# The low half of a decay product moved from ScalarE to GpSimd, with a semaphore for each half

## What was changed

ScalarE makes only the high half. GpSimd makes the low half in one instruction over all four heads, ahead of mdt. Each half has its own semaphore; TensorE waits for both, and so does VectorE before it overwrites the split `dt * A`.

```diff
--- before.py
+++ after.py
@@ -345,7 +345,8 @@
         conv_step, halo_ready, xbc_ready = sem("conv_step"), sem("halo_ready"), sem("xbc_ready")
 
         xb_full, xb_copied = sem("xb_full"), sem("xb_copied")
-        at_ready, mdt_ready, d_full, e_full, exp_done = (sem("at_ready"), sem("mdt_ready"), sem("d_full"),
+        at_hi_ready, at_lo_ready = sem("at_hi_ready"), sem("at_lo_ready")
+        mdt_ready, d_full, e_full, exp_done = (sem("mdt_ready"), sem("d_full"),
                                                          sem("e_full"), sem("exp_done"))
         ldt_ready, xw_ready, cdec_ready = sem("ldt_ready"), sem("xw_ready"), sem("cdec_ready")
         g_full, att_ready, y_full, st_full, s_updated = (sem("g_full"), sem("att_ready"), sem("y_full"),
@@ -651,7 +652,8 @@
                 reached(pe, xb_copied, i.of(CPT, c))
                 nc.tensor.transpose(bank[B_XB][:, 0:P], xbc[b][:, 0, tok], ident[:])
                 nc.tensor.transpose(bank[B_XB][:, P:2 * P], xbc[b][:, 1, tok], ident[:]).then_inc(xb_full, 1)
-                pe.wait_ge(at_ready, i.of(2 * CPT, 2 * c + 2))
+                pe.wait_ge(at_hi_ready, i.of(CPT, c + 1))
+                pe.wait_ge(at_lo_ready, i.of(CPT, c + 1))
                 reached(pe, exp_done, i.of(2 * CPT, 2 * c))
 
                 for psum, ones_in, full in ((bank[B_D], after, d_full), (bank[B_E], ones, e_full)):
@@ -913,12 +915,11 @@
 
                 act.wait_ge(dt_step, i.of(DT_STEPS, DT_STEPS))
                 reached(act, e_full, i.of(CPT, c))
-                for at, das in ((at_hi, das_hi), (at_lo, das_lo)):
-                    for h in range(H):
-                        col = c * H + h
-                        op = nc.scalar.activation(at[:, h, :], tri[:], ACT.Copy,
-                                                  scale=das[b][:, col:col + 1].bitcast(F32))
-                    op.then_inc(at_ready, 1)
+                for h in range(H):
+                    col = c * H + h
+                    op = nc.scalar.activation(at_hi[:, h, :], tri[:], ACT.Copy,
+                                              scale=das_hi[b][:, col:col + 1].bitcast(F32))
+                op.then_inc(at_hi_ready, 1)
 
             def load_exp_table(n):
 
@@ -1249,7 +1250,8 @@
                 after_step(17)
                 V.tensor_tensor(das[:], dts[b][:], neg_a[:], ALU.mult).then_inc(dt_step, 1)
                 after_step(18)
-                reached(dve, at_ready, i.of(2 * CPT, -2 * CPT))
+                reached(dve, at_hi_ready, i.of(CPT, -CPT))
+                reached(dve, at_lo_ready, i.of(CPT, -CPT))
                 V.tensor_copy(das_hi[b][:], das[:]).then_inc(dt_step, 1)
                 after_step(19)
                 V.tensor_tensor(das_lo[b][:], das[:], das_hi[b][:].bitcast(F32), ALU.subtract).then_inc(dt_step, 1)
@@ -1722,6 +1724,10 @@
             def decay_inputs(i, c, b):
 
                 pool.wait_ge(dt_step, i.of(DT_STEPS, DT_STEPS))
+                reached(pool, e_full, i.of(CPT, c))
+                G.tensor_tensor(at_lo[:], over_heads(tri[:]),
+                                over_queries(das_lo[b][:, c * H:(c + 1) * H].bitcast(F32)),
+                                ALU.mult).then_inc(at_lo_ready, 1)
                 reached(pool, ldt_ready, i.of(CPT, c))
                 G.tensor_tensor(mdt[:], over_heads(tri[:]), over_queries(dts[b][:, c * H:(c + 1) * H]),
                                 ALU.mult).then_inc(mdt_ready, 1)
```

## What the kernel has to compute

```python
a = (dt * A).reshape(B, c, Q, H).transpose(0, 1, 3, 2)
cs = jnp.cumsum(a, axis=-1)
Ldec = jnp.where(tri, jnp.exp(cs[..., :, None] - cs[..., None, :]), 0.0)
att = jnp.einsum('bchqn,bchkn->bchqk', Cc, Bc) * Ldec
Yd = jnp.einsum('bchqk,bchkp->bchqp', att, Xdt)
states = jnp.einsum('bchq,bchqn,bchqp->bchpn', dec_end, Bc, Xdt)
Yo = jnp.einsum('bchqn,bchpn,bchq->bchqp', Cc, prev, jnp.exp(cs))
```

## Baseline

| | before |
|---|---|
| median of the runs | 1130.88 us |
| profiled execution, time / span | 1131.3 us / 1129.6 us |
| mean granted TensorE clock | 0.973 |
| TensorE busy (PE) | 1044.2 us, 92% |
| VectorE (DVE) | 736.9 us, 65% |
| GpSimd (POOL) | 631.4 us, 56% |
| ScalarE (ACT) | 500.8 us, 44% |

### Profiler output for the unedited kernel

The page is one execution under the profiler, slowest core; times in us unless marked ns, Lnnn a source line. Parts: engine busy times, 40 slices in busy tenths (PEclk is TensorE's granted clock), DMA queues, the critical chain, the costliest instruction groups (busy, mean ns, idle before and its releaser), DMA issues. The chain is left out here.

```text
span 1129.6 us, 15546 instructions
## 1 busy us (share of the span) xinstructions
PE 1044.2 (92%) x5074; PEld 860.2 (76%) x5074; DVE 736.9 (65%) x1401; ACT 500.8 (44%) x913; POOL 631.4 (56%) x601
## 2 busy tenths in 40 slices
PE   5789999988739999999999999999999999999995
PEld 4678877877528888878878887887888778888884
DVE  6778877778764554587366656764666685666645
ACT  4578777776622333443223334522334442333420
POOL 6323433445633777664687766648776636876500
PEclk9899999999969999999999999999999999999998
DMA  5200111111202333673623338644334734333723
GB/s 187 95 28 29 58 56 46 48 48 65 75 10 71 107 110 110 215 261 102 208 75 112 112 121 279 225 128 161 112 112 154 276 122 167 112 112 124 267 94 121
DMA packets 68039, 138.84 MB, mean 123 GB/s; under 512 B 7680, under 2 KB 14080, under 8 KB 67840
## 3 DMA queue, kind: packets, MB, share of 16 engines
q1 hardware_dynamic: 67968, 137.95, 36.1%
HBM read 99.12 MB, written 38.80 MB: 122 GB/s over the span
## 5 line engine op out<-in xcount | busy, mean ns | idle before, releaser
L1649 POOL TENSOR_TENSOR slot_lo<-slot_raw,slot_hi 128x448 fp32r<-128x448 f32 x200 | 230.7, 1187 | 135.1 <-ACT slot_hi L991 135.1
L744 PE MATMUL bank<-hf_hi,slot_hi 128*128 128x512 f32 x700 | 273.9, 391 | 13.3 <-DVE hf_lo L1388 10.0
L744 PE MATMUL bank<-hf_hi,slot_lo 128*128 128x512 f32 x700 | 272.9, 390 | 0.0
L744 PE MATMUL bank<-hf_lo,slot_hi 128*128 128x512 f32 x700 | 272.9, 390 | 0.0
L744 PEld LDWEIGHTS bank<-hf_hi,slot_hi 128*128 128x128 f32 x700 | 131.8, 188 | 43.2 <-issue 10.3
L807 PE MATMUL bank<-dn_hi,a_hi 128*128 128x512 f32 x400 | 158.2, 395 | 4.3 <-DVE a_lo L1395 4.2
L808 PE MATMUL bank<-dn_lo,a_hi 128*128 128x512 f32 x400 | 156.3, 391 | 0.0
L809 PE MATMUL bank<-dn_hi,a_lo 128*128 128x512 f32 x400 | 156.2, 390 | 0.0
L1395 DVE TENSOR_TENSOR a_lo<-araw,a_hi 128x512 fp32r<-128x512 f32 x100 | 103.3, 1042 | 81.0 <-ACT a_hi L1043 80.8
L744 PEld LDWEIGHTS bank<-hf_lo,slot_hi 128*128 128x128 f32 x700 | 131.8, 188 | 27.2
L744 PEld LDWEIGHTS bank<-hf_hi,slot_lo 128*128 128x128 f32 x700 | 131.7, 188 | 27.3
(11 more groups left out here) (160 smaller groups left out, 1931.0 us busy)
## 6 DMA issues: line engine op xcount, KB each, us to landing
act_scratch<-prod SPq DMA_DIRECT2D x50, 512.0 KB, 2.9
araw<-act_scratch SPq DMA_DIRECT2D x100, 256.0 KB, 3.2
slot_raw<-in_w_gu SPq DMA_DIRECT2D x50, 384.0 KB, 3.8
dn_raw<-in_w_dn SPq DMA_DIRECT2D x50, 256.0 KB, 4.8
a<-in_w_gu SPq DMA_DIRECT2D x50, 128.0 KB, 3.2
xin<-in_x SPq DMA_DIRECT2D x16, 256.0 KB, 2.9
xres<-in_x SPq DMA_DIRECT2D x16, 256.0 KB, 2.6
h_scratch<-h1b SPq DMA_DIRECT2D x16, 256.0 KB, 2.0
```

The lines of the kernel that those rows point to most:

```text
L744: mm = nc.tensor.matmul(psum[:], w[slot][:, wb, k, :], h[:, xb, k, :], start=start and k == 0 and i == 0, stop=k == 1 and i == 2, skip_gro ...
L1649: G.tensor_tensor(lo[:, part], w[:, part], hi[:, part].bitcast(F32), ALU.subtract).then_inc(wt_lo, 1)
```

## On the chip

The kernel needs nearly the same time, 0.29% less.

| | before | after |
|---|---|---|
| median | 1130.88 us (1128.07 to 1131.41, 7 runs) | 1126.8 us (1125.23 to 1128.59, 7 runs) |
| ratio after / before | | 0.9971, 95% interval 0.996 to 0.9981 |
| span of the profiled execution | 1129.6 us | 1125.0 us |
| mean granted TensorE clock there | 0.973 | 0.978 |
| ScalarE / GpSimd / VectorE busy | 500.8 / 631.4 / 736.9 us | 482.7 / 653.6 / 744.2 us |

A forecast was written before the change was run, and what follows sets the result against it. The prediction took TensorE (92% busy) to bound the kernel. Gains of 3.5 us at seven later waits and 1.2 us at the first chunk, less 0.7 us at the mixer's end, made 4.0 us: 1126.9 us, range 1121.8 to 1131.2.

The forecast's parts named there:

- Only TensorE's idle time can be won, and it is the wait for the low product: TensorE, 92% busy, can win only idle time: in the mixer 18.2 us over nine waits, each ended by the last low product.
- ScalarE gets 1.17 us per chunk back, and GpSimd's product takes 1.04 us: Decay products: ScalarE sheds 1.17 us; GpSimd's 1.04 us is hidden; nine waits shrink at most 1.17 us each, 10.5 in all.
- The second GpSimd product may move the convolution taps back and eat the gain: VectorE's taps, the activations behind them and ScalarE's high product may move back by up to 1.04 us.
- 0.5 us of gain: Seven later TensorE waits, at the second chunk of steady tiles: 0.5 us gained at each, 3.5 us together.
- 1.2 us at the first chunk, where GpSimd is idle: First chunk of the mixer: a gain of 1.2 us, as GpSimd is idle there.
- 0.7 us off for the end of the mixer: End of the mixer, where GpSimd also prepares weights: 0.7 us taken off the gain.
- The rival, y_lo_b held by GpSimd's second product so that the output projection waits, in about twelve chunks: VectorE's y_lo_b held 1.04 us, TensorE's output projection waits in about twelve chunks: 1136 us; chance of slower 0.11.

## Afterwards

### Why the time came out as forecast and the reasons did not

The forecast of 1126.9 us met the measured 1126.8 us by luck: the terms of its sum failed, and about 4 us came from another place than the one it named. **The main cause of the gain is TensorE's granted clock, above all in the first 80 us, and not the shorter waits.** The kernel before with TensorE's waits filled by throwaway matmuls, and with no decay product any earlier, took 1126.77 us (ratio 0.997), as much as the change gained (0.9971). The changed kernel with such fillers took 1128.74 us (0.9979): on top of the fillers the change was worth nothing. The mean granted clock over all executions goes the same way: 0.974 before (25 runs), 0.977 in the changed kernel (7 runs), 0.981 in the filled kernel before (6 runs).

The traces put a size on both. Chunks of 128 tokens are counted from 0, and the scores of a chunk are the decay matmuls that wait for the products. Chunk 3's scores start at 96.82 us before, at 93.84 us in the filled kernel before, and at 92.88 us in the changed one. So in these single traces the clock, with no decay product earlier, gave 3.0 us up to there, and 1.0 us is left for the shorter waits.

- *Only TensorE's idle time can be won, and it is the wait for the low product.* This step failed. TensorE was the right engine, but what it loses is not only the idle time: work behind a wait can run at half clock, and the forecast put that at nothing. From 26 to 300 us the clock was at half rate for 26.2 us before and 13.5 us after (worked out from the granted clock of the profile's windows, idle time included). The way from chunk 1 to chunk 2 took 18.40 us with such a stretch and 17.13 us without. The Trainium skill, "TensorE: Matmul & The Clock Gate", section "HAM oscillation — how this bites in real kernels", tells of waits between bursts of matmuls after which the array starts again at the low rate; the stretch behind the 3.00 us wait at chunk 1 before agrees with it (0.63 us for a matmul that takes 0.40 us at full clock), but not every wait did this: behind one of 3.33 us in the changed kernel the same matmul took 0.39 us.
- *ScalarE gets 1.17 us per chunk back, and GpSimd's product takes 1.04 us.* Right: ScalarE's busy time fell by 18.1 us over 16 chunks (1.13 us each), and the product's median is 1.042 us.
- *The second GpSimd product may move the convolution taps back and eat the gain.* The mechanism was right, and its size was too small: the taps of a steady tile (one in the middle of the mixer) took 3.63 us instead of 2.85, ScalarE's wait for them rose from 1.01 to 1.75 us, and TensorE's wait fell from 1.85 to 1.53 us only. Other small waits then made the tile 0.25 us longer (33.95 us instead of 33.7), where 0.5 us of gain was put down. With the low product left out in the later tiles the taps were back at 2.85 us, a tile took 32.69 us and the kernel 1118.9 us; with the low product on GpSimd in all tiles but the first it took 1130.0 us (ratio 0.9994). So the later tiles gave nothing, and GpSimd's instruction is what took ScalarE's saving back.
- *1.2 us at the first chunk, where GpSimd is idle.* Failed: the first chunk's scores start at 45.24 us, against 45.22 before. GpSimd was idle, but VectorE was not: it was at the first taps, and the high product started at 43.93 us instead of 42.74, about as late as the low one had. The wait that brought about that much is the second chunk's, which fell from 3.00 to 1.91 us.
- *0.7 us off for the end of the mixer.* The sign was right, and the size was 1.2 us: the last two chunks took 34.54 us instead of 33.37.
- *The rival, y_lo_b held by GpSimd's second product so that the output projection waits, in about twelve chunks.* In the steady tiles it did not come: y_lo_b took 1.02 us (1.07 before) and slipped in between the two GpSimd products; the projection's first matmul came 0.4 us later in its tile (9.62 us behind the chunk's scores instead of 9.24). Near the end, between the scores of chunks 13 and 14, TensorE did wait once at the projection, with and without fillers; neither the kernel before nor its filled form has this wait:

```profile
276.52 1.04 POOL L1728 TENSOR_TENSOR at_lo<-tri,das_lo 128x512 fp32r<-128x512 f32 x1 [2.60 <-DVE das_lo L1257]
...
276.99 1.12 DVE L1303 TENSOR_TENSOR y_lo_b<-ysum,y_hi_b 128x512 fp32r<-128x512 f32 x1
...
278.21 0.47 PE L603 MATMUL bank<-wout_hi,y_hi_b 128*128 128x512 f32 x1 [0.86 <-issue]
```

The profile names no releaser for these 0.86 us, but the projection starts 0.1 us after the end of y_lo_b, which began inside GpSimd's low product. How much of it is that product's doing isn't shown.

The missing term was the clock. What was won and lost at the waits comes, by an estimate from the traces, to a loss of about 0.8 us: 1.1 us won at the second chunk, three steady tiles between chunks 3 and 9 at 0.25 us lost each, and 1.2 us lost at the end. Chunks 9 to 13 are left out of it: there the changed kernel won 2.0 us, with the clock at 1.00 where the kernel before shows 0.91 and 0.96. Most of the gain lies in the first tile: the change confined to it took 1128.2 us (ratio 0.9972), 2.7 of the 4.1 us in the medians. That the first tile's instructions fell otherwise in time, so that less of TensorE's work met the half rate, is argued from the traces and not shown by a run.

What stays open is how the gain of the first tile divides. With GpSimd's product in the first chunk alone the kernel took 1128.24 us (ratio 0.9979), though the first chunk's scores started only 0.4 us earlier and the second chunk's wait was no shorter; in the second chunk alone it took 1129.95 us (0.9984, up to 0.9999). The clock differs from execution to execution of one kernel (mean 0.970 to 0.977 over 25 runs of the kernel before), and each kernel left one trace. With the first tile untouched and the change in all later tiles, the second chunk's scores came 1.6 us earlier than in the trace of the kernel before. So which stretch is lost to which instruction isn't settled.

### What to carry to other kernels

An instruction moved to an engine with time to spare still has to be checked against the engine that shares something with it: GpSimd's 1.04 us came back as longer taps on VectorE, and these fed the very activation that was to be made earlier. Where TensorE sets the time, read the granted clock by stretch before pricing a wait: here filling the waits with throwaway matmuls was worth as much as the change, 0.30%, without moving any work. One trace per kernel does not settle a gain of a few us: before a trace is used to explain a median, compare its own time with that median. And a total that comes out as forecast proves no step of the sum; confining the change to some tiles and then filling the waits is what told the terms apart.

### What the runs showed of the hardware

While GpSimd works on tiles in SBUF, some VectorE instructions stand still until it is through and others don't. In the changed kernel's timeline:

```profile
49.66 1.28 POOL L1764 TENSOR_TENSOR cdec<-xbc,dec 128x512 f32<-128x512 f32 x1
...
50.44 0.17 DVE L1214 TENSOR_TENSOR dt_v<-bank,par 128x8 f32<-128x8 f32 x1
50.64 0.34 DVE L1216 SCALAR_TENSOR_TENSOR dt_n<-dt_v 128x8 f32<-128x8 f32 x1
...
115.53 1.29 POOL L1764 TENSOR_TENSOR cdec<-xbc,dec 128x512 f32<-128x512 f32 x1
...
115.64 1.19 DVE L1216 SCALAR_TENSOR_TENSOR dt_n<-dt_v 128x8 f32<-128x8 f32 x1
...
149.64 1.27 DVE L1218 TENSOR_SCALAR dt_m<-dt_v 128x8 f32<-128x8 f32 x1
```

dt_n works on 128x8 elements with two inputs in SBUF (dt_v twice). Both times it ended within 0.1 us of GpSimd's instruction: it took 1.19 us where it started early in that one and 0.34 us where it started late. Where it started just ahead of one, at 149.55 us, it took 0.17 us. dt_v, of the same size, has one input in PSUM and one in SBUF and took 0.17 us all eight times, in the middle of GpSimd's instruction at 50.44 us too. The Trainium skill, "SBUF — State Buffer", section "Who interferes with whom", says that a VectorE instruction with two SBUF inputs contends with a GpSimd instruction that reads SBUF, and that one with at most one such input, outside the two-port modes, does not; the rows of dt_n and dt_v agree. dt_m has a single input, in SBUF, and took 0.16 us seven times, but 1.27 us beside GpSimd's cdec at 149.64 us; whether it ran in a two-port mode no trace shows.

A wait's length did not decide whether half clock followed: before, the 1.87 us wait that ended at 198 us was followed by such a stretch (0.63 us for the matmul of at_lo), and after, the 3.33 us wait that ended at 231 us was not (clock 1.00 from 210 to 250 us).
